# Two double banks for the first expert layer instead of three, and expert work in half blocks

## What was changed

`hidden` gets two double banks (PSUM banks 0 to 3), so that `hidden(n)` may start when GELU n-2 is done. The other four banks are single: one for each half of `experts`, one for the small stages, one for the routing transpose. PE's block is now: two `hidden`, half of the `experts` matmuls of the block before, two `hidden`, the other half, and then the small stage. The stages are assigned to other blocks, some a sample earlier or later, and what DVE, ACT and POOL do for them is moved with them. Some input rings have one buffer more, and the loads run one sample further ahead. The diff, cut to its core:

```diff
--- before.py
+++ after.py
-XRING, TRING, LRING = 6, 2, 3
+XRING, TRING, LRING = 7, 3, 3
 
 DOWN, DB, LG, LB, UP, UB = 0, 256, 257, 259, 261, 517
 PW = UB + D
 
-EARLY = {0: "down", 1: "up", 2: "project0", 3: "project1", 4: "turn", 5: "heads0", 6: "heads1", 7: "logits"}
-AHEAD = {"down": 2, "up": 2, "turn": 2, "heads0": 2, "heads1": 2, "logits": 2, "project0": -1, "project1": -1}
 DRAINS = {"down": 1, "up": 1, "turn": 2, "heads0": 1, "heads1": 1, "route": 1, "logits": 1, "project0": 1, "project1": 1, "experts": 1}
-LATE = {5: ("route", 1)}
 SUMS = 2 * GROUPS
-FIRST = ((1, "down", 0), (1, "up", 0), (0, "down", 1), (1, "turn", 0), (0, "up", 1), (1, "heads0", 0), (0, "heads1", 0),
-         (1, "logits", 0), (0, "turn", 1), (1, "heads0", 1), (0, "heads1", 1), (0, "logits", 1))
+FIRST_PAIR = (("down", 2), ("up", 2), ("turn", 2), ("heads0", 2), ("heads1", 2), ("logits", 2), ("down", 3), ("up", 3))
+BEFORE = {0: (1, 3), 1: (4, 5), 2: (6, 8), 3: (9, 11), 4: (11, 13), 5: (14, 19)}
+BEHIND = {0: (3, 4), 1: (5, 6), 2: (8, 9), 4: (13, 14)}
+FIRST = ((2, "down", 0), (2, "up", 0), (3, "down", 1), (2, "turn", 0), (3, "up", 1), (2, "heads0", 0), (3, "heads1", 0),
+         (2, "logits", 0), (3, "turn", 1), (2, "heads0", 1), (3, "heads1", 1), (3, "logits", 1))
...
+def stage(p, g):
+
+    if p == 0:
+        return FIRST_PAIR[g]
+    name, s = (("turn", p + 2), ("heads0", p + 2), ("heads1", p + 2), ("logits", p + 2),
+               ("project0", p - 1), ("down", p + 3), ("up", p + 3), ("project1", p - 1))[g]
+    return (name, s) if real(s) and p < SAMPLES else (None, None)
+
+
 def bank_counts():
 
-    fills, drains = [0, 0], [0, 0]
+    fills, drains = [0] * 4, [0] * 4
     where, vacant, filled, drained = {}, {}, {}, {}
 
     def use(bank, key):
@@ -66,15 +75,15 @@
     for p in range(SAMPLES + 1):
         for g in range(BLOCKS):
             k = BLOCKS * p + g
-            if real(p + AHEAD[EARLY[g]]) and not (g in (2, 3) and p == SAMPLES):
-                use(1, (EARLY[g], p + AHEAD[EARLY[g]]))
             if k == 0:
-                use(1, ("route", 0))
+                use(3, ("route", 0))
             if 0 <= k - 1 < LAST:
                 use(0, ("experts", k - 1, 0))
                 use(1, ("experts", k - 1, 1))
-            if g in LATE and real(p + LATE[g][1]) and p < SAMPLES:
-                use(0, (LATE[g][0], p + LATE[g][1]))
+            if stage(p, g)[0]:
+                use(2, stage(p, g))
+            if g == 5 and real(p + 1):
+                use(3, ("route", p + 1))
...
-        single = [psum[:, 6], psum[:, 7]]
+        single = [psum[:, 4 + i] for i in range(4)]
...
-        last_project = [psum[:, 4, 0:D], psum[:, 5, 0:D]]
+        last_project = [psum[:, 0, 0:D], psum[:, 1, 0:D]]
 
         def hidden_banks(n):
-            i = n % 3
+            i = n % 2
...
                     k = BLOCKS * p + g
-                    if g == 0 and real(p + 2):
-                        add_up_bias(p + 2)
-                    if g == 2 and real(p + 2):
-                        inverse_deviation(p + 2)
-                    if g == 5 and real(p):
+                    name, s = stage(p, g)
+                    if name == "down":
+                        add_up_bias(s)
+                    if k > 0 and stage((k - 1) // BLOCKS, (k - 1) % BLOCKS)[0] == "up":
+                        inverse_deviation(stage((k - 1) // BLOCKS, (k - 1) % BLOCKS)[1])
+                    if k > 0 and stage((k - 1) // BLOCKS, (k - 1) % BLOCKS)[0] == "heads1":
+                        low_parts(stage((k - 1) // BLOCKS, (k - 1) % BLOCKS)[1])
+                    if g == 2 and 1 <= p < SAMPLES:
+                        bias_residual(p - 1)
+                    if g == 7 and p == SAMPLES - 1:
                         bias_residual(p)
-                    if g == 7 and real(p + 2):
-                        low_parts(p + 2)
                     if 0 <= k - 1 < LAST - 1:
...
                         gelu(GE * k + j)
-                        if j == 0 and g == 1 and real(p + 1):
-                            half_angle(p + 1)
-                        if j == 1 and g == 0 and real(p + 2):
-                            rectify(p + 2)
-                        if j == 1 and g == 7 and real(p + 2):
-                            high_parts(p + 2)
+                        if j == 1 and k == 0:
+                            half_angle(1)
+                        if j == 1 and k > 0:
+                            name, s = stage((k - 1) // BLOCKS, (k - 1) % BLOCKS)
+                            if name == "logits":
+                                half_angle(s)
+                            if name == "down":
+                                rectify(s)
+                            if name == "heads1":
+                                high_parts(s)
...
                     k = BLOCKS * p + g
-                    conditioned, chosen, mixed = real(p + 2), real(p + 1), real(p - 1) and p < SAMPLES
-                    if g == 0 and chosen:
-                        choose(p + 1, 2, 7)
-                    if g == 1:
-                        if k == 1:
-                            keep_route(0)
-                        if chosen:
-                            choose(p + 1, 7, 8)
-                        if conditioned:
-                            residual(p + 2)
-                            statistics(p + 2)
-                    if g == 2:
-                        if chosen:
-                            choose(p + 1, 9, 10)
-                        if mixed:
-                            finish(p - 1, 0)
-                        if chosen:
-                            choose(p + 1, 10, 11)
-                    if g == 3:
-                        if conditioned:
-                            normalise(p + 2)
-                        if mixed:
-                            finish(p - 1, 1)
-                        if chosen:
-                            choose(p + 1, 11, 12)
-                    if g == 4:
-                        if chosen:
-                            choose(p + 1, 12, 13)
-                        if conditioned:
-                            scale_ynT(p + 2)
-                        if chosen:
-                            choose(p + 1, 13, 14)
-                    if g == 5:
-                        if chosen:
-                            choose(p + 1, 14, 15)
-                        if conditioned:
-                            keep_heads(p + 2, 0)
-                        if chosen:
-                            choose(p + 1, 15, CHOOSE)
-                    if g == 6:
-                        if chosen:
-                            keep_route(p + 1)
-                        if conditioned:
-                            keep_heads(p + 2, 1)
-                    if g == 7:
-                        if conditioned:
-                            logit_differences(p + 2)
-                            choose(p + 2, 0, 2)
+                    if k > 0:
+                        name, s = stage((k - 1) // BLOCKS, (k - 1) % BLOCKS)
+                        if name == "up":
+                            residual(s)
+                            statistics(s)
+                            aggregate(s)
+                        if name == "turn":
+                            scale_ynT(s)
+                        if name in ("heads0", "heads1"):
+                            keep_heads(s, int(name[-1]))
+                        if name == "logits":
+                            logit_differences(s)
+                        if name in ("project0", "project1"):
+                            finish(s, int(name[-1]))
+                    if k == 1:
+                        keep_route(0)
+                    if g == 6 and real(p + 1):
+                        keep_route(p + 1)
+                    if g == 6 and real(p + 2):
+                        choose(p + 2, 0, 1)
+                    if g in BEFORE and real(p + 1):
+                        choose(p + 1, *BEFORE[g])
                     if 0 <= k - 1 < LAST:
-                        for h in range(2):
-                            weight(k - 1, h)
-                            if k == LAST:
-                                sum_last(h)
-                    if g == 1:
-                        if conditioned:
-                            aggregate(p + 2)
-                        if chosen:
-                            choose(p + 1, 8, 9)
+                        weight(k - 1, 0)
+                        if k == LAST:
+                            sum_last(0)
+                    if g in BEHIND and real(p + 1):
+                        choose(p + 1, *BEHIND[g])
+                    if k == 2:
+                        normalise(2)
+                    if k == BLOCKS:
+                        normalise(3)
+                    if p >= 1 and g == 7 and real(p + 3):
+                        normalise(p + 3)
+                    if 0 <= k - 1 < LAST:
+                        weight(k - 1, 1)
+                        if k == LAST:
```

(143 more changed lines are left out.)

## The program it belongs to

```python
# 16 samples x 256 tokens x 256; a profile of down/up weights is chosen per sample
z = relu(x @ Wd + bd); y = x + z @ Wu + bu
n = layernorm(y) * g + b
h = n @ Wm + bm
t = h.reshape(-1, 32)                    # 8 heads of 32 per token
w = softmax(t @ expert_emb)              # 16 experts
topw, topi = top_k(w, 2)
hmid = gelu(einsum('td,edi->tei', t, W1) + b1)    # every expert, hidden width 128
eo = einsum('tei,eio->teo', hmid, W2) + b2
comb = (take_along_axis(eo, topi) * topw).sum(1)
out = x + comb.reshape(...) @ Wo + bo
```

## Baseline

| | |
|---|---|
| time, median of 3 runs | 680.66 us (680.04 to 681.58) |
| the profiled execution's own time | 680.46 us |
| its span | 678.7 us |
| PE busy | 631.8 us (93%) |
| ACT busy | 554.4 us (82%) |
| DVE busy | 514.9 us (76%) |
| POOL busy | 401.8 us (59%) |
| mean granted TensorE clock | 0.986 |
| GELU, 128x1024 | x512, 533.2 us busy, mean 1116 ns |
| `hidden` matmul, 128x512 | x1024, 315.8 us busy, mean 430 ns |
| `experts` matmul, 128x256, 32 rows out | x4096, 248.5 us busy, mean 383 ns |

### Its profile

The page is one execution under the profiler, slowest core; times in us unless marked ns, Lnnn a source line. Parts: engine busy times, 40 slices in busy tenths (PEclk is TensorE's granted clock), DMA queues, the critical chain, the costliest instruction groups (busy, mean ns, idle before and its releaser), DMA issues.

```text
span 678.7 us, 14893 instructions
## 1 busy us (share of the span) xinstructions
PE 631.8 (93%) x5728; PEld 403.1 (59%) x5728; DVE 514.9 (76%) x1072; ACT 554.4 (82%) x569; POOL 401.8 (59%) x387
## 2 busy tenths in 40 slices
PE   4779999999999999999999999999999999999996
PEld 3545666666566666656666566666656666655553
DVE  1868796878869687887869788786978878677344
ACT  1377988879898887988888889888888988898983
POOL 2226656567675655766566576666656665565563
PEclk9799999999999999999999999999999999999998
DMA  8569797869679686877968687696959869483920
GB/s 202 150 177 224 183 210 165 192 153 218 148 185 215 137 197 157 210 163 164 222 145 200 148 207 177 157 214 144 211 133 213 189 140 213 99 210 96 216 65 16
DMA packets 39928, 116.46 MB, mean 172 GB/s; under 512 B 5810, under 2 KB 26674, under 8 KB 35762
## 3 DMA queue, kind: packets, MB, share of 16 engines
q1 hardware_dynamic: 39858, 115.52, 73.5%
HBM read 100.82 MB, written 14.68 MB: 170 GB/s over the span
## 4 chain that ended last, share of the span: by engine, by line
PE 66%; DVE 23%; issue 5%; ACT 2%; DMA 2%; SPq 1%; DVEq 0%
PE psum L811 28%; PE psum L820 24%; DVE wout L606 7%; PE psum L786 4%; PE psum L755 4%; DVE t_rest L528 3%; PE psum L733 2%; ACT hid L432 2%; PE psum L769 2%; DVE t_q L534 2%; DVE t_one L525 2%; DMA hid<-in_w 1%; DVE hT L492 1%; DVE t_q L570 1%; PE psum L778 1%
## 5 line engine op out<-in xcount | busy, mean ns | idle before, releaser
L432 ACT ACTIVATE hid<-psum,b_s 128x1024 f32<-128x1024 f32 x512 | 533.2, 1116 | 90.5 <-PE psum L811 90.5
L353 POOL TENSOR_TENSOR total<-total,wout 128x512 f32<-128x512 f32 x190 | 244.4, 1286 | 178.8 <-DVE wout L606 164.4
L811 PE MATMUL psum<-parts,w_s 128*128 128x512 f32 x1024 | 315.8, 430 | 4.0 <-ACT hid L432 3.8
L606 DVE SCALAR_TENSOR_TENSOR wout<-psum,b_s,wb 128x256 f32<-128x256 f32 x512 | 218.7, 478 | 59.0 <-PE psum L820 54.7
L820 PE MATMUL psum<-hid,w_s 128*32 128x256 f32 x4096 | 248.5, 383 | 1.7 <-DVE wout L606 1.7
L811 PEld LDWEIGHTS psum<-parts,w_s 128*128 128x128 f32 x1024 | 181.2, 190 | 85.6 <-issue 40.7
L820 PEld LDWEIGHTS psum<-hid,w_s 128*32 128x32 f32 x4096 | 120.4, 110 | 114.4 <-ACT hid L432 36.8
L348 POOL TENSOR_TENSOR total<-wout 128x512 f32<-128x512 f32 x32 | 42.6, 1330 | 51.3 <-DVE wout L606 51.3
L492 DVE TENSOR_SCALAR hT<-psum,bm_s 128x256 f32<-128x256 f32 x30 | 14.5, 483 | 35.0 <-PE psum L755 35.0
L335 POOL TENSOR_TENSOR lo<-hT,hi 128x256 fp32r<-128x256 f32 x32 | 27.3, 869 | 15.6 <-ACT hi L404 14.8
L755 PE MATMUL psum<-ynT,wm_s 128*128 128x256 f32 x128 | 34.7, 398 | 1.6 <-DVE ldiff L501 1.6
(11 more groups left out here) (56 smaller groups left out, 368.8 us busy)
## 6 DMA issues: line engine op xcount, KB each, us to landing
wb<-route_scratch SPq DMA_DIRECT2D x124, 512.0 KB, 9.0
parts<-parts_scratch SPq DMA_DIRECT2D x64, 256.0 KB, 7.1
xT<-in_xt SPq DMA_DIRECT2D x16, 256.0 KB, 5.3
pf<-in_prof SPq DMA_DIRECT2D x16, 256.0 KB, 5.9
xin<-in_x SPq DMA_DIRECT2D x16, 256.0 KB, 6.2
parts_scratch<-hi SPq DMA_DIRECT2D x32, 128.0 KB
parts_scratch<-lo SPq DMA_DIRECT2D x32, 128.0 KB
out_rows<-fin SPq DMA_DIRECT2D x15, 256.0 KB, 5.2
```

The lines of the kernel that those rows point to most:

```text
L353: nc.gpsimd.tensor_tensor(total[:], total[:], wout[:, g, h * HALF:(h + 1) * HALF], ALU.add).then_inc(summed, 1)
L432: nc.scalar.activation(hid[k % 2][:, j], hidden_banks(n), ACT.Gelu, bias=b1_s[:, e:e + 1]).then_inc(gelu_done, 1)
L606: last = nc.vector.scalar_tensor_tensor(out=wout[:, g, at:at + TOK], in0=single[h][:, j * TOK:(j + 1) * TOK], scalar=b2_s[:, e:e + 1], in1 ...
L811: last = nc.tensor.matmul(hidden_banks(n)[:, cols], w1_s[:, e], parts[c][:, cols], start=True, stop=True)
```

## Timing with the edit

Change in run time: +8.3%.

| | before | after |
|---|---|---|
| time, median | 680.58 us (680.04 to 681.58, 4 runs) | 737.0 us (735.99 to 737.54, 4 runs) |
| ratio to before | | 1.0825, 95% interval 1.0807 to 1.0844 |
| span of the profiled execution | 678.7 us | 734.2 us |
| mean granted TensorE clock | 0.986 | 0.986 |

A forecast was written before the change was run, and what follows sets the result against it. PE was taken to bound the kernel, busy 93% of the span. The longer block adds 128 x (5.35 - 4.79) = +71 us; less 20.4 us of shared-bank waits this gives +51 us: 731 us, range 706 to 752.

The forecast's parts named there:

- The direction and the size: Whole kernel: slower by 51 us, to 731 us; chance 0.91 of slower by over 0.2%.
- neither engine covers the other: In each block after the change, ACT is idle about 1.2 us, and neither PE nor ACT covers the other.
- The sum over 128 blocks: All blocks: 128 x (5.35 - 4.79) = +71 us, less 20.4, gives +51 us.
- The chain through GELU: Fourth `hidden` waits for its block's second GELU, starting about 2.95 us into the block; this sets the new period.
- the stage behind it: Small stage, now at the block's end after half of `experts`: 0.67 us of the 5.35 us block.
- although PE could be there after some 2.0: PE could reach the fourth `hidden` some 2.0 us into the block, against about 2.95 through GELU.
- The first switch lies under the wait and costs nothing more: The block's first switch between `hidden` and `experts` lies under the wait for GELU: no added time.
- The gain: PE's waits for the shared banks go: 15.6 + 4.8 = 20.4 us in all.
- The rival (no gap at a passage, 660 us): Small matmuls leave no gap, GELU wait is hidden, only 20.4 us come off: 660 us; faster by over 0.2%: chance 0.07.
- Start and tail: The kernel's start and tail should stay as they were; no size given.

## Afterwards

### Why the prediction was right, and which of its terms were off

**The main cause.** The kernel became 56.4 us slower because a block that took 4.79 us on TensorE now takes 5.47. Half of the 0.68 us is the second passage a block between the 128x128 matmuls of the first expert layer and the 128x32 matmuls of the second: with the small stage moved into the wait for GELU the block still took 5.13 us, 0.34 above before, and the kernel 715.0 us. The other half, 5.47 - 5.13 = 0.34, is the wait of the block's fourth first-layer product for the second GELU, which two double banks bring and which that same move took away. What the change gains is smaller: 15.6 + 4.8 = 20.4 us of waits of PE for shared banks are gone. Over one sample of eight blocks: 39.9 + 8 x 0.34 + 8 x 0.34 - 20.4 / 15 = 44.0 us, against 43.5 measured between two routing transposes in the middle of the run.

**The direction and the size: right.** 731 us was forecast and 737.0 measured. The forecast said that neither engine covers the other, with ACT idle about 1.2 us a block; the trace after shows 0.98 and 1.22.

**The sum over 128 blocks: near by luck in part.** It multiplied 5.35 - 4.79 = 0.56 by 128 and took off 20.4, which gives 51. With the measured 0.68 the same sum gives 87 - 20.4 = 67, ten above the 56.4 measured. A block without a small stage, of which there are some at the end of the run, grew only from 4.47 to 4.61 us, and was counted like the others. And a sample in the middle of the run grew by 43.5 - 39.9 = 3.6 us where 8 x 0.68 is 5.4: 1.8 us came back, more than the 20.4 / 15 = 1.4 that the rows label as waits. So a block forecast 0.12 us too short met a sum that counted too many blocks in full.

**The chain through GELU: right, the stage behind it too short.** It was reckoned that the fourth first-layer product starts 2.95 us into the block; it started at 3.03, as the first GELU started 0.86 us into the block and not 0.77. Behind it stood 0.65 to 0.75 for its matmuls (0.66 measured), 1.06 for half of the small matmuls (1.00) and 0.67 for the stage (0.78). The stage is the term that was undersized: it had been read where it follows first-layer matmuls, and here it follows the 128x32 ones, with 0.41 us in which no weights are loaded ahead of it. With the 0.08 on the GELU chain this is the block's 5.47 against 5.35.

**The step that was wrong: "although PE could be there after some 2.0".** By the starts in the trace PE could have been at the fourth product after 1.22 + 1.00 + 0.57 = 2.8 us: two products with a passage, half of the small matmuls, and the third product, which the 2.0 seems to leave out. So the fourth product came not nearly a microsecond late but 0.2 us, and the block lost a third of one: the second group of four first-layer matmuls took 1.47 us with the wait in it and 1.13 without. The block's sum did not suffer, as it followed the chain through GELU and not PE's work; but a reader would have taken the bank wait for the whole cause, and the move that takes it away recovered 22 of 56 us (5.9 us of a new stall are in that).

**"The first switch lies under the wait and costs nothing more": true only of the block as it stands.** With the GELU wait filled, both passages showed: the block stopped at 5.13 and did not come back to 4.79. The two halves of the loss are halves in this order of taking them away.

**The gain: right, if a little small.** The waits for shared banks of the routing transpose (15.6 us) and of the up stage (4.8 us) are gone from PE's rows. By the starts, the block with the transpose went from 6.08 to 5.79 us and the one with the up stage from 5.44 to 5.36, while the others grew.

**The rival (no gap at a passage, 660 us): refuted.** With one passage more in the kernel before and three double banks kept, the kernel took 746.4 us; with two more, 800.5. Neither is the passage alone, as the small matmuls then also waited for DVE to read the stage from the bank that they share (19.5 us in three groups of waits, in the first of them). The price itself is read from pieces of 8, 16 and 32 small matmuls, which took 0.57, 1.00 and 1.86 us to the next start: a fixed 0.14, with 0.19 more on the first-layer side. In the kernel with one passage more, an undisturbed block took 5.24 us, 0.12 of them such a wait, which leaves the same 0.33. The Trainium skill, page "TensorEngine Tiling (Array Packing)", section "Key Properties", says that changing the tiling mode, not just the tile, drains TensorE. The traces agree as far as they go: the weight loads stood idle 0.36 to 0.41 us at each change of shape, with no engine to wait for, and two changes a block more cost 0.34 us. Between first-layer matmuls (fp32r) and a small stage (fp32) of the same shape they did not stand idle, so it is not the change of type.

**Start and tail: nearly right.** They "should stay"; 5.1 us came ahead of the second routing transpose and 2.6 behind the last. The first two blocks cost nothing: the third starts at 43.59 us in both kernels. The third block itself takes 7.2 us before and 11.1 after. In both, DVE starts to weight only when the first routing weights have landed, at about 47 us (46.96 and 47.16), and PE waits for that ahead of its small matmuls: 1.72 us before, when all four first-layer products of the block are done, and 3.30 after, when two are done and two are still to come. After, 1.34 us for the normalisation follow. No run takes these terms apart.

### What to carry to other kernels

Count how often TensorE changes between matmul shapes in a period, and price a change from the distance of starts across it: pieces of two sizes give the fixed part and the part per matmul. When a buffer is taken from a ring, follow the chain of the consumer (here two GELUs of 1.00 and 1.12 us behind the first product) and also lay out the producer's own work to the same point; the period is the later of the two, and their difference tells which remedy can help. Work that does not itself wait there, such as the small stage, belongs into the wait: that move alone took the changed kernel from 737.0 to 715.0 us.

### What the runs showed of the hardware that was not expected

PE's busy time is no measure of its work here: the same 5728 matmuls are 631.8 us busy before and 700.8 after. The records overlap (sixteen small matmuls stand with 1.07 us, and the next group starts after 1.00), so the 0.3 us that a passage costs counts as busy time. The granted clock fell after a stall in the run with the stage moved into the wait. Its timeline of PE at that place:

```profile
86.79 1.07 PE L829 MATMUL psum<-hid,w_s 128*32 128x256 f32 x16
91.55 1.12 PE L755 MATMUL psum<-ident_s,yn 128*128 128x128 f32 x4 [3.02 <-DVE yn L505]
93.45 1.94 PE L829 MATMUL psum<-hid,w_s 128*32 128x256 f32 x16
...
97.33 1.11 PE L829 MATMUL psum<-hid,w_s 128*32 128x256 f32 x16
```

PE was idle for 3.02 us, and the next sixteen small matmuls took 1.94 instead of 1.07 us; the mean granted clock was 0.83 from 80 to 100 us and 1.00 from 100 to 120 us, so for some microseconds the lower level (1.2 GHz) was granted. That sample took 47.4 us instead of 41.5.
